# Four graph layers on one core: layer two's two gather stages joined, normalizing moved into the projections, division moved into the output loop

## The chip, the cores and the metric

One core of one Trainium2 chip runs the whole program in one launch. The metric is device microseconds of an execution. The engines are TensorE (PE, matmuls; PEld is its weight load), VectorE (DVE), ScalarE (ACT), GpSimd (POOL) and SyncE (SP, which issues transfers). They share the on-chip memory SBUF (128 partitions) and the accumulation memory PSUM; the large tables lie in HBM.

## The reference

There are 6250 nodes with 256 float32 features each and 100000 edges, given as `src`, `dst` (sorted by `dst`) and two edge types. Four residual layers follow one another:

```python
for layer in (L0, L1, L2, L3):
    h = relu((x - mean(x)) / sqrt(var(x) + 1e-5))       # by node
    x = x + layer(h)

# L0: two SAGE convolutions: mean over a node's edges of h[src] @ w_l, plus h @ w_r + b
# L1: for each of 8 relations a table h @ W[r].T; 8 heads; weights are a softmax over a
#     node's edges of leaky_relu(src score + dst score); the weighted sum of h_src
# L2: support = h @ weight;  w = alpha[edge_type_11]
#     out = segment_sum(w * support[src], dst) + segment_sum(w * support[dst], src) + bias
#     (the edges are walked in both directions)
# L3: as L1 with one table and 2 heads of 64; then relu(out + gat_bias) @ lin_W + lin_b, and relu
```

## The kernel before, in words

**Data.** x and acc stay in SBUF as 49 blocks of 128 nodes (`NB` = 49, in loops 7 x 7, `NI` and `U`). The edges are sorted twice into 832 tiles of 128 (`T`), by `dst` and by `src`; an order keeps for each tile its block (`tile_bucket`), for each block its last tile (`ends`), and for each edge its row in the block (`local`), its weight and its other node. The order by `src` is written to HBM by scatters that the stages carry along one part each: `scatter_part` issues `ASIDE[tag]` of them on POOL (L954), and layer two reads it back.

**Stages.** The program is a list of stages. Each is a `Box` of buffers and semaphores with one `nc.Block` in which every engine has its own instruction list, and each ends with a barrier of all engines. The tags name the stages and begin the names of the buffers: e0, g0, s0p, g1, s1p (layer zero), l1x, l1f, n1, l1p, l1a, l1d (one), n2, l2p, l3x, l3f, l3w, l2d, l2r, l2a (two, with layer three's weights prepared in between), n3, l3p, l3c, l3a, l3d, l3o (three).

**`normalize` (n1, n2, n3).** VectorE takes mean and variance of the 49 blocks (`statistics`, L473), ScalarE the root, VectorE the reciprocal and the shift; then ScalarE writes relu(rstd * x + shift) of each block to acc (L763).

**`project` (s0p, s1p, l2p, l3p, l3o).** For each block ScalarE copies the source to a stage of four buffers (L862), TensorE turns it by 128 columns (L873), VectorE copies it out of PSUM (L903), TensorE multiplies by the weights (L887), and VectorE's `finish` writes the result. TensorE turns block b+1 before it multiplies block b; the loop runs 7 times over 7 blocks. SP stores seven blocks when they are finished. `relation_tables` (l1p) is the same with eight relations (ScalarE's stage is L1704).

**`gather_sum` (g0, g1, l2d, l2r).** For groups of 8 tiles with four slots: VectorE stages the indices (L644) and builds one-hot matrices (weighted by the edge's weight), POOL issues one gather a tile (L569), TensorE multiplies the one-hot matrix with the rows and adds into the PSUM bank of the tile's block (L627), and when a block's last tile is summed, ScalarE empties the bank (L588) and fills it for the block four later (`RUNS` = 4). l2d fills with zeros and unpacks the second order on VectorE meanwhile; l2r fills with l2d's sums (`clear=False`). l2a then adds bias and x in two instructions (L1881, L1883).

**`attention` (l1a, l3a).** 52 steps of 16 tiles, six steps to one pass of the loop. In a step VectorE makes the scores of group k+2 (`make_scores`, which TensorE turns in `turn_scores`), finds block maxima (`find_tops`), lowers the scores of group k+1 (`lower`) and weighs the gathered rows (L1419, `weigh_rows`); ScalarE makes the weights (L1110) and empties and refills the banks (L1126, L1128); POOL gathers the rows (L1081) into the room that x has in the other stages, which is why x is parked in HBM. l1d and l3d bring x back and divide on VectorE.

**Layer three's ends.** l3c splits the destination scores into three bf16 parts (L1942 to L1948). l3d takes the reciprocal of the summed weights (L1955), multiplies, adds `gat_b` and takes the relu, all on VectorE over all blocks. l3o is a `project` with one source of 128 columns, whose `finish` adds the bias (L1973) and then relu and residual (L1976).

## Time and profile before

| what | value |
|---|---|
| median of 3 runs | 9218.67 us (9218.57 to 9220.12) |
| the profiled execution | 9228.56 us, its span 9226.8 us |
| TensorE busy | 4722.0 us (51% of the span) |
| VectorE busy | 4089.5 us (44%) |
| ScalarE busy | 1836.3 us (20%) |
| POOL busy | 6381.2 us (69%) |
| granted clock, mean | 0.765 |

The span is the profiled execution from its first to its last instruction. Busy shares are averages over stages of very different make, so a share alone does not say what a stage waits for. "issue" is time in which an engine waited for nothing that the profile shows; an engine's name with q behind it is its instruction queue. L12 is line 12 of the kernel.

### The profile page before, as it was taken

The numbers are of one execution on the slowest core, as the hardware profiler recorded it, in microseconds if no ns is written. First come the engines' busy times: TensorE is split into PE (matmuls) and PEld (weight loads), VectorE is DVE, ScalarE is ACT, GpSimd is POOL, SyncE is SP. The second block draws the span as 40 slices with busy tenths as digits, with TensorE's granted clock in tenths as the row PEclk, the third lists the DMA queues.
The fourth block names the chain that finished last, engine by engine and source line by source line (L and its number), as shares of the span: only waits on it lengthen the run. The fifth ranks groups of instructions, "written<-read, shape, count | busy, mean of one in ns | idle before, by whom it ended". The sixth has DMA issues, their size and how long they took to land. (4 is left out here: it accounts for less than half of the span.)

```text
span 9226.8 us, 124217 instructions
## 1 busy us (share of the span) xinstructions
PE 4722.0 (51%) x20884; PEld 3519.2 (38%) x20885; DVE 4089.5 (44%) x13681; ACT 1836.3 (20%) x5176; POOL 6381.2 (69%) x6566
## 2 busy tenths in 40 slices
PE   0000045554655556795666644555555555355565
PEld 0000034443544445343444423444444443345453
DVE  7785055555311113336777753222222222555554
ACT  0000000000100001214666642000000000355553
POOL 2777777776677775677777755777767776377770
PEclk9999987776877778897888876777777776555555
DMA  1001045555433333235444432333343334333332
GB/s 50 2 2 39 2 143 156 156 156 130 125 104 104 104 104 90 96 136 146 118 116 117 114 84 75 105 105 105 105 94 105 105 104 88 114 80 79 79 80 63
DMA packets 446894, 894.47 MB, mean 97 GB/s; under 512 B 148278, under 2 KB 265268, under 8 KB 439732
## 3 DMA queue, kind: packets, MB, share of 16 engines
q0 software_dynamic: 276352, 607.67, 25.9%
q1 hardware_dynamic: 170164, 282.83, 9.1%
q8 instruction: 108, 1.77, 0.1%
q14 instruction: 270, 2.21, 0.1%
HBM read 767.69 MB, written 108.83 MB: 95 GB/s over the span
## 5 line engine op out<-in xcount | busy, mean ns | idle before, releaser
L569 POOL DMA_INDIRECT g_rows<-h,g_idx x1664 | 1597.2, 960 | 546.4 <-issue 505.6
L627 PE MATMUL g_part<-g_rows,g_hot 128*128 128x257 f32 (+1 forms) x3328 | 1197.6, 537 | 888.8 <-DMA g_rows<-h,g_idx 880.6
L627 PEld LDWEIGHTS g_part<-g_rows,g_hot 128*128 128x128 f32 x3328 | 913.2, 281 | 1141.2 <-issue 939.5
L1081 POOL DMA_INDIRECT k_x<-l_rows,l3a_idx x832 | 798.6, 960 | 407.1 <-issue 236.7
L217 POOL DMA_INDIRECT rec_dst<-so_rec_ring,so_addr_ring x781 | 774.5, 992 | 385.4 <-issue 239.9
L1081 POOL DMA_INDIRECT k_x<-l_rows,l1a_idx x832 | 849.3, 1021 | 275.8 <-issue 230.6
L569 POOL DMA_INDIRECT l2r_rows<-support,l2r_idx x832 | 789.8, 949 | 277.6 <-issue 252.9
L569 POOL DMA_INDIRECT l2d_rows<-support,l2d_idx x832 | 789.9, 949 | 261.1 <-issue 252.6
L1218 PE MATMUL l1a_part<-k_x,l1a_hot 128*128 128x264 f32 x1664 | 633.9, 504 | 439.6 <-ACTq L1129 324.8
L627 PE MATMUL l2r_part<-l2r_rows,l2r_hot 128*128 128x256 f32 x1664 | 613.2, 548 | 450.4 <-DMA l2r_rows<-support,l2r_idx 447.6
L627 PE MATMUL l2d_part<-l2d_rows,l2d_hot 128*128 128x256 f32 x1664 | 602.9, 541 | 460.7 <-DMA l2d_rows<-support,l2d_idx 460.7
L1218 PE MATMUL l3a_part<-k_x,l3a_hot 128*128 128x130 f32 x1664 | 561.3, 488 | 374.0 <-DVEq L1411 225.9
L627 PEld LDWEIGHTS l2r_part<-l2r_rows,l2r_hot 128*128 128x128 f32 x1664 | 467.9, 288 | 595.7 <-issue 491.7
L627 PEld LDWEIGHTS l2d_part<-l2d_rows,l2d_hot 128*128 128x128 f32 x1664 | 460.9, 284 | 603.0 <-issue 502.3
L1218 PEld LDWEIGHTS l3a_part<-k_x,l3a_hot 128*128 128x128 f32 x1664 | 415.4, 310 | 434.9 <-issue 407.4
L1218 PEld LDWEIGHTS l1a_part<-k_x,l1a_hot 128*128 128x128 f32 x1664 | 308.0, 226 | 565.4 <-issue 549.9
L588 ACT COPY k_acc<-g_part 128x257 f32<-128x257 f32 (+1 forms) x98 | 36.6, 374 | 2066.6 <-PE g_part L627 2047.9
L1126 ACT COPY k_acc<-l1a_part x832 | 315.2, 379 | 401.1 <-issue 258.9
L644 DVE TENSOR_SCALAR g_idx<-k_rel_other 128x8 int32 (+1 forms) x104 | 19.4, 187 | 834.2 <-PE g_part L627 830.3
L644 DVE TENSOR_SCALAR l2r_idx<-l2s_other 128x8 int32 (+1 forms) x104 | 19.7, 189 | 776.9 <-PE l2r_part L627 774.8
L954 POOL DMA_INDIRECT rec_src<-l1p_records x300 | 287.7, 959 | 105.5 <-issue 96.4
L1744 PE MATMUL l1p_result<-l1t_wT,l1p_turned_sb 128*128 128x512 f32 x784 | 352.2, 603 | 14.3 <-DVE l1p_turned_sb L1758 14.3
(426 smaller groups left out, 8464.0 us busy)
## 6 DMA issues: line engine op xcount, KB each, us to landing
g_keyrow<-edge_keys SPq DMA_DIRECT2D x104, 512.0 KB, 4.1
l_rows<-l1p_out SPq DMA_DIRECT2D x49, 1056.0 KB
g_rows<-h,g_idx POOLq DMA_INDIRECT x1664, 2.8
l1a_local_row<-edge_locals SPq DMA_DIRECT2D x52, 512.0 KB
l3a_local_row<-edge_locals SPq DMA_DIRECT2D x52, 512.0 KB
k_x<-l_rows,l1a_idx POOLq DMA_INDIRECT x832
l2d_rows<-support,l2d_idx POOLq DMA_INDIRECT x832, 2.7
l2r_rows<-support,l2r_idx POOLq DMA_INDIRECT x832, 2.7
```

The costliest lines, as they stand in the source:

```text
L217: pool.indirect_dma_start(out=rec_d, out_offset=bass.IndirectOffsetOnAxis(ap=addr_ring[:, u:u + 1], axis=0), in_=rec_ring[:, u, :], in_off ...
L569: pool.indirect_dma_start(out=rows[:, j, u, 0:width], out_offset=None, in_=table, in_offset=bass.IndirectOffsetOnAxis(ap=idx[:, j, u:u + 1 ...
L588: nc.scalar.copy(acc[:, b, 0:cols], part[:, b % RUNS, 0:cols])
L627: nc.tensor.matmul(flat(part[:, bass.ds(buckets[u] % RUNS, 1), 0:cols]), hot[:, j, u, :], rows[:, j, u, 0:cols], start=False, stop=True, s ...
L644: nc.vector.tensor_scalar(idx[:, j, :], index[:, bass.ds(k * G, G)], shift, None, ALU.arith_shift_right).then_inc(staged, 1)
L954: pool.indirect_dma_start(out=c.rec_src_d, out_offset=bass.IndirectOffsetOnAxis(ap=part[:, u, 4:5], axis=0), in_=part[:, u, 0:4], in_offse ...
L1081: pool.indirect_dma_start(out=rows[:, slot * GA + u, :], out_offset=None, in_=table, in_offset=bass.IndirectOffsetOnAxis(ap=idx[:, j, u:u ...
L1126: nc.scalar.copy(row, bank)
L1218: nc.tensor.matmul(flat(part[:, bass.ds((walk[u - u0] // BANK) % BANKS, 1), 0:cols]), hot[j % 3][:, u, :], rows[:, slot * GA + u, :], star ...
L1744: last = nc.tensor.matmul(result[j][:, 0:n], turned_sb[:, u % 4, k * P:(k + 1) * P], w[:, k, :], start=(k == 0), stop=(k == 1))
```

## The change

- The stages n1, n2 and n3 go. `relation_tables` and `project` get the normalization: VectorE takes the moments at the stage's start (`measure`), ScalarE the root (`take_root`), and the instruction that copied a block to the stage becomes the one that normalizes it (`normal_row`). Their scatters of the second order (32 and 30) are spread over s0p, s1p, l1p and l2p; the total stays.
- l2d and l2r become one `gather_sum` with two passes, one for each order. The tile counts of the second order go on from the first's (`ends` from `T + 1`). VectorE adds the bias to x in seven pieces, then unpacks the second order; the banks of the first pass are filled with x, those of the second with the first pass's sums; emptying a bank of the second pass writes x, the sum over its columns (`minus_mean`) and, by a second pass over the bank, the sum of squared distances (`spread`). l2a goes, and l3p's norm uses these moments.
- l3c's split runs behind l3p's last block. In l3a (the attention with `R == 1`) VectorE makes the scores of group k+2 before it lowers group k+1, and TensorE turns them behind the twelfth tile of a step, not behind the sixteenth.
- l3d and l3o become `divided_output`: x comes in seven pieces; VectorE takes the reciprocal of the sums; ScalarE stages the two heads scaled by it; VectorE's copy out of PSUM adds `gat_b` (now one value a partition) and takes the relu; VectorE adds `lin_b`, ScalarE takes the relu, and POOL adds x. The loop over blocks is written out on all engines but TensorE.

```diff
-ASIDE = {"e0": 26, "s0p": 90, "s1p": 90, "l1x": 8, "l1f": 10, "n1": 32, "l1p": 300, "l1d": 38, "n2": 30, "l2p": 44, "l3f": 6, "l3w": 4}
+ASIDE = {"e0": 26, "s0p": 100, "s1p": 100, "l1x": 8, "l1f": 10, "l1p": 316, "l1d": 38, "l2p": 70, "l3f": 6, "l3w": 4}
...
+                    nc.vector.tensor_scalar(order.ends[:, :], bucket_end[0:1, :], float(k * T + 1), None, ALU.add)
+                    dve.drain()
+                    nc.vector.memset(order.ends[:, NB - 1:NB], (k + 1) * T + 1)
...
-def gather_sum(nc, tag, c, order, index, table, acc, width, weighted=False, count=False, clear=True, load=(), fresh=None, shift=0,
-               unpacked=None):
+def gather_sum(nc, tag, c, order, index, table, acc, width, weighted=False, count=False, load=(), fresh=None, shift=0,
+               then=None, into=None):
...
+    passes = [(order, index, shift)] + ([(then, then.other, 0)] if then else [])
...
+                for n in range(len(passes)):
+                    with nc.gpsimd.Fori(0, NH // DEEP) as g:
+                        for j in range(DEEP):
+                            hold(pool, staged, g * DEEP + (n * NH + j + 1), held)
...
+                    if into is None:
+                        row = c.zeros[:, 0:cols]
+                    elif r < NB:
+                        act.wait_ge(biased, r // U + 1)
+                        row = into.x[:, r, :]
                     else:
-                        nc.scalar.copy(part[:, b % RUNS, 0:cols], acc[:, b, 0:cols])
...
+                        row = acc[:, r - NB, 0:cols]
+                    nc.scalar.copy(part[:, r % RUNS, 0:cols], row)
...
+                runs = NB * len(passes)
...
+                for r in range(runs):
+                    n, b = divmod(r, NB)
+                    end = act.value_load(passes[n][0].ends[0:1, b:b + 1], min_val=n * T + 1, max_val=(n + 1) * T + 1)
...
-                    nc.scalar.copy(acc[:, b, 0:cols], part[:, b % RUNS, 0:cols])
+                    bank = part[:, r % RUNS, 0:cols]
+                    if n and into:
+                        nc.scalar.activation(into.x[:, b, :], bank, ACT.Copy, accum_out=into.minus_mean[:, b:b + 1])
+                        act.drain()
+                        nc.scalar.mul(into.minus_mean[:, b:b + 1], into.minus_mean[:, b:b + 1], -1.0 / D)
+                        act.drain()
+                        nc.scalar.activation(square[:, :], bank, ACT.Square, bias=into.minus_mean[:, b:b + 1],
+                                             accum_out=into.spread[:, b:b + 1])
+                    else:
+                        nc.scalar.copy(acc[:, b, 0:cols], bank)
                     act.drain()
-                    if b + RUNS < NB:
-                        fill(b + RUNS)
+                    if r + RUNS < runs:
+                        fill(r + RUNS)
                         act.drain().then_inc(emptied, 1)
...
+                for n, (by, _, _) in enumerate(passes):
+                    with nc.tensor.Fori(0, NH // DEEP) as g:
...
+                                pe.wait_ge(emptied, (buckets[u] & 63) + (n * NB + 1))
+                                nc.tensor.matmul(flat(part[:, bass.ds((buckets[u] + n * NB) % RUNS, 1), 0:cols]), hot[:, j, u, :],
+                                                 rows[:, j, u, 0:cols], start=False, stop=True,
+                                                 skip_group_check=True).then_inc(summed, 1)
...
+                for q in range(NI if then else 0):
+                    part_x = into.x[:, q * U:(q + 1) * U, :]
+                    nc.vector.tensor_tensor(part_x, part_x, into.bias[:, :].rearrange("p (o d) -> p o d", o=1)
+                                            .broadcast_to([P, U, D]), ALU.add)
+                    dve.drain().then_inc(biased, 1)
+                for q in range(PIECES if then else 0):
                     dve.wait_ge(piece_in, q * 16 + 16)
...
+                for n in range(len(passes)):
...
+                            dve.wait_ge(summed, g * (DEEP * G) + (n * T + (j + 1) * G + 1))
...
+                    for j in range(DEEP if n + 1 < len(passes) else 0):
+                        dve.wait_ge(summed, (n + 1) * T - (DEEP - 1 - j) * G + 1)
+                        stage(j, j, n + 1)
...
+def measure(nc, dve, norm):
+    rstd, shift, moments = norm.rstd, norm.shift, norm.moments
+    if moments is None:
+        statistics(nc, dve, norm.x, norm.stats, norm.mv)
+        nc.vector.tensor_scalar(rstd[:, :], norm.mv[:, :, 1], EPS, None, ALU.add)
+    else:
+        nc.vector.tensor_scalar(rstd[:, :], moments.spread[:, :], 1.0 / D, EPS, ALU.mult, ALU.add)
+    dve.drain().then_inc(norm.var_ready, 1)
+    dve.wait_ge(norm.std_ready, 1)
+    nc.vector.reciprocal(rstd[:, :], rstd[:, :])
+    dve.drain()
+    if moments is None:
+        nc.vector.scalar_tensor_tensor(out=shift[:, :], in0=norm.mv[:, :, 0], scalar=-1.0, in1=rstd[:, :],
+                                       op0=ALU.mult, op1=ALU.mult)
+    else:
+        nc.vector.tensor_tensor(shift[:, :], moments.minus_mean[:, :], rstd[:, :], ALU.mult)
+
+
+def take_root(nc, act, norm):
+    act.wait_ge(norm.var_ready, 1)
+    nc.scalar.activation(norm.rstd[:, :], norm.rstd[:, :], ACT.Sqrt)
+    act.drain().then_inc(norm.std_ready, 1)
+
+
+def normal_row(nc, norm, out, b):
+    return nc.scalar.activation(out, flat(norm.x[:, bass.ds(b, 1), :]), ACT.Relu, bias=norm.shift[:, bass.ds(b, 1)],
+                                scale=norm.rstd[:, bass.ds(b, 1)])
...
+                            if norm:
+                                normal_row(nc, norm, stage[:, u % 4, :], b).then_inc(staged, 1)
...
+                if tail:
+                    dve.drain()
+                    tail(dve)
...
-                    sum_rows(g, j, range(8, GA), *second)
-                    if comes(k + 2):
+                    sum_rows(g, j, range(8, 12), *second)
+                    if comes(k + 2) and R == 1:
+                        turn_scores(k + 2, j % 2)
+                    sum_rows(g, j, range(12, GA), *second)
...
                         find_tops(k + 1, (j + 1) % 2)
+                    if comes(k + 2) and R == 1:
+                        make_scores(g, j + 2)
+                    if comes(k + 1):
                         lower(k + 1, (j + 1) % 2)
                     if comes(k + 3):
                         make_hotT(g, j + 3)
-                    if comes(k + 2):
+                    if comes(k + 2) and R > 1:
                         make_scores(g, j + 2)
...
-                    nc.scalar.copy(stage[:, u % 4, :], flat(h[:, bass.ds(b, 1), 0:D])).then_inc(staged, 1)
+                    normal_row(nc, norm, stage[:, u % 4, :], b).then_inc(staged, 1)
...
-    normalize(nc, "n2", c, x, acc)
...
-                store=[(acc[:, :, 0:D], support_d)])
-        prepare3()
-        gather_sum(nc, "l2d", c, by_dst, by_dst.rel_other, support_d, acc, D, weighted=True, shift=3, unpacked=by_src)
-        gather_sum(nc, "l2r", c, by_src, by_src.other, support_d, acc, D, weighted=True, clear=False)
...
+                store=[(acc[:, :, 0:D], support_d)], norm=(x,))
+        prepare_weights3(nc, c, a, v)
+        v.x, v.bias = x, bias
+        gather_sum(nc, "l2d", c, by_dst, by_dst.rel_other, support_d, acc, D, weighted=True, shift=3, then=by_src, into=v)
...
-        normalize(nc, "n3", c, x, acc)
...
-        on_vector(nc, "l3c", c, [], split_near)
+        project(nc, "l3p", c, [], [w[:, 0, :], w[:, 1, :]], cols,
+                lambda dve, b, ps: nc.vector.tensor_scalar(flat(acc[:, bass.ds(b, 1), 0:cols]), ps, 1.0, None, ALU.mult),
+                store=[(acc[:, :, 0:H3 * C3], rows_d), (x, c.x_d)], norm=(x, v), tail=split_near)
...
+
+
+
+def divided_output(nc, tag, c, x, acc, rden, v, out_d):
...
+            def _(sp):
+                rows = c.x_d.rearrange("(b p) d -> p b d", p=P)
+                for i in range(NI):
+                    sp.dma_start(x[:, i * U:(i + 1) * U, :], rows[:, i * U:(i + 1) * U, :]).then_inc(x_in[i], 16)
...
+            def _(pool):
+                pool.wait_ge(ready, 1)
+                for b in range(NB):
+                    if b % U == 0:
+                        pool.wait_ge(x_in[b // U], 16)
+                    pool.wait_ge(relued, b + 1)
+                    pool.tensor_tensor(x[:, b, :], x[:, b, :], whole[:, b % 4, :], ALU.add).then_inc(finished, 1)
...
+            def _(act):
+                act.wait_ge(divided, 1)
+                act.wait_ge(ready, 1)
+                for b in range(NB + 3):
+                    if b < NB:
+                        act.wait_ge(copied, b + (U - 2))
+                        for hd in range(H3):
+                            nc.scalar.activation(stage[:, b % U % 4, hd * D3:(hd + 1) * D3], acc[:, b, hd * C3:hd * C3 + D3],
+                                                 ACT.Copy, scale=rden[:, b, hd:hd + 1]).then_inc(staged, 1)
+                    if b >= 3:
+                        act.wait_ge(biased, b + 2)
+                        nc.scalar.activation(whole[:, (b - 3) % 4, :], whole[:, (b - 3) % 4, :], ACT.Relu).then_inc(relued, 1)
...
+                def turn(b, u):
+                    pe.wait_ge(staged, b * H3 + H3)
+                    pe.wait_ge(copied, b + (U if u == 0 else U - 1))
+                    nc.tensor.transpose(turned[u % 2][:, 0:P], stage[:, u % 4, :], c.ident[:, :]).then_inc(turns, 1)
...
+                        pe.wait_ge(copied, b + U + 1)
+                        pe.wait_ge(biased, b + (4 if u == 0 else 3))
+                        nc.tensor.matmul(result[u % 2][:, 0:D], turned_sb[:, u % 4, :], v.lin[:, :],
+                                         start=True, stop=True).then_inc(product, 1)
...
+                m = acc[:, :, 0:H3 * C3].rearrange("p b (h c) -> p b h c", h=H3)
+                nc.vector.tensor_scalar(rden[:, :, :], m[:, :, :, D3], 1e-30, None, ALU.max)
...
+                nc.vector.reciprocal(rden[:, :, :], rden[:, :, :])
+                dve.drain().then_inc(divided, 1)
+                dve.sem_inc(copied, U)
+                dve.sem_inc(biased, 4)
+                dve.drain().then_inc(ready, 1)
+
+                def copy_turned(b, u):
+                    dve.wait_ge(turns, b + 1)
+                    nc.vector.tensor_scalar(turned_sb[:, u % 4, :], turned[u % 2][:, 0:P], v.gat_b[:, 0:1], 0.0,
+                                            ALU.add, ALU.max).then_inc(copied, 1)
+
+                copy_turned(0, 0)
+                for b in range(NB):
+                    u = b % U
+                    if b + 1 < NB and u + 1 < U:
+                        copy_turned(b + 1, u + 1)
+                    dve.wait_ge(product, b + 1)
+                    if b >= 4:
+                        dve.wait_ge(finished, b - 3)
+                    nc.vector.tensor_tensor(whole[:, b % 4, :], result[u % 2][:, 0:D], v.lin_b[:, :], ALU.add).then_inc(biased, 1)
+                    if b + 1 < NB and u + 1 == U:
+                        copy_turned(b + 1, 0)
```

## Rows read from the trace of the kernel before

**Rows 1.** Timeline, end of s1p: start, length, instruction, idle before and releaser

```profile
3646.23 0.96 POOL L954 DMA_INDIRECT rec_src<-s1p_records  x1 [0.30 <-issue]
...
3664.38 0.35 SPq L949 DMA_DIRECT2D l1x_records<-todo  x1
```

**Rows 2.** Timeline, n1 to l1p

```profile
3709.51 16.11 DVE L473 BATCH_NORM_STATS2 n_stats<-k_x  x49 [1.43 <-PEq L72]
...
3730.80 24.18 ACT L763 ACTIVATE k_acc<-k_x,n_shift,n_rstd  x49 [1.18 <-DVEq L749]
...
3756.51 0.71 ACT L1704 COPY l1p_stage<-k_acc 128x256 f32 x2 [1.53 <-DVEq L1754]
```

**Rows 3.** Timeline, start of l1a

```profile
4156.55 0.07 DVE L1268 MEMSET l1a_ahead<- 128x8 f32 x1 [5.11 <-PEq L72]
```

**Rows 4.** Timeline, n2 to l2p

```profile
5545.74 0.95 POOL L954 DMA_INDIRECT rec_src<-n_records  x1 [8.02 <-DMA n_records<-todo]
...
5564.71 24.17 ACT L763 ACTIVATE k_acc<-k_x,n_shift,n_rstd  x49 [1.20 <-DVEq L749]
...
5595.75 0.42 ACT L862 ACTIVATE l2p_stage<-k_acc 128x256 f32 x1 [6.87 <-DVEq L899]
...
5664.57 0.37 SPq L796 DMA_DIRECT2D l3x_raw<-in_L_gnn_W_dram  x1
```

**Rows 5.** Timeline, end of l3w

```profile
5685.82 0.96 POOL L954 DMA_INDIRECT rec_src<-l3w_records  x1 [0.30 <-issue]
...
5689.14 0.33 SPq L547 DMA_DIRECT2D l2d_records<-rec_src  x1
```

**Rows 6.** Timeline, start of l2d

```profile
5694.60 1.04 POOL L569 DMA_INDIRECT l2d_rows<-support,l2d_idx  x1 [7.82 <-DVE l2d_idx L644]
...
5707.73 0.79 PE L627 MATMUL l2d_part<-l2d_rows,l2d_hot 128*128 128x256 f32 x1 [14.17 <-DMA l2d_rows<-support,l2d_idx]
...
5716.89 0.39 DVE L644 TENSOR_SCALAR l2d_idx<-k_rel_other 128x8 int32 x1 [0.43 <-issue]
```

**Rows 7.** Timeline of POOL, l2d to l2r

```profile
6736.79 0.94 POOL L569 DMA_INDIRECT l2d_rows<-support,l2d_idx  x1 [0.30 <-issue]
...
6762.06 1.03 POOL L569 DMA_INDIRECT l2r_rows<-support,l2r_idx  x1 [24.33 <-DVE l2r_idx L644]
```

**Rows 8.** Timeline, l2a to l3p

```profile
7825.90 13.22 DVE L1881 TENSOR_TENSOR k_acc<-k_acc,l_bias 128x12544 f32<-128x12544 f32 x1 [49.50 <-PEq L72]
...
7900.10 1.03 ACT L862 ACTIVATE l3p_stage<-k_acc 128x256 f32 x3 [1.17 <-DVEq L899]
```

**Rows 9.** Timeline of VectorE and of POOL, l1d

```profile
5504.35 13.71 DVE L1851 TENSOR_TENSOR k_acc<-k_acc,l_rden 128x1568 f32<-128x1568 f32 x8
...
5507.27 1.40 POOL L954 DMA_INDIRECT rec_src<-l1d_records  x1 [0.31 <-issue]
```

**Rows 10.** Timeline of VectorE, l3c to l3a

```profile
7955.01 0.21 DVE L1942 CAST l_near<-k_acc 128x98 bf16<-128x98 f32 x1 [6.73 <-PEq L72]
...
7956.97 0.06 DVE L1268 MEMSET l3a_ahead<- 128x2 f32 x1 [0.74 <-PEq L72]
```

**Rows 11.** Waits, 8060 to 9060 us: waiter <- waited for: us, times, longest

```profile
DVE k_x L1419 <- ACT k_x L1110: 269.4, 48, 6.7
...
ACT k_acc L1126 <- issue: 257.7, 480, 3.6
```

**Rows 12.** Timeline, end of l3a, l3d and l3o

```profile
9097.24 0.27 ACT L1128 COPY l3a_part<-k_zeros 128x130 f32 x1
...
9118.94 0.32 DVE L1955 TENSOR_SCALAR l_rden<-k_acc 128x98 f32<-128x98 f32 x1 [45.23 <-DMA k_x<-x_parked]
...
9138.70 0.51 ACT L862 ACTIVATE l3o_stage<-k_acc 128x128 f32 x2 [41.18 <-DVEq L899]
...
9218.57 0.42 DVE L1976 SCALAR_TENSOR_TENSOR k_x<-l_relu,k_x 128x256 f32 x1 [0.17 <-issue]
```

**Rows 13.** Windows, l3o: us, PE PEld DVE ACT POOL busy, PEclk, DMA, GB/s

```profile
9165.00:9180.00 15.00, 12.73 (x29) 6.63 (x27) 9.95 (x29) 2.67 (x9) 0.00 (x0) 0.50 0.23 79
```

## Prediction: what bounds each stage, the change part by part, and the sum

> **What bounds the kernel now.** The program is a string of stages, each closed by a barrier, so a stage is worth only what its last wait makes it. The chain that ended last reaches back only into the output stage here; the stages were therefore read one by one in the timeline, first where POOL stands idle, then what the stage after it starts with. Three kinds are found. Stages with a row gather or scatter for each step are as long as POOL's issue: 0.94 us and 0.30 us between, 1.25 us for a gather, nothing else waited for [rows 7]. Table stages (s0p, s1p, l1p, l2p, l3p) are as long as the loop over 49 node blocks, with POOL's scatters of the second edge order beside them. Between these lie stages in which one engine works alone and all others wait: n1, n2, l2a, n3, l3c, l3d. The change takes most of the third kind away, so the sum goes by those and not by busy shares.
>
> **Ten more scatters in s0p and s1p.** In s1p the last of 90 starts at 3646.2, 0.96 us and 0.30 us of gap, and the next stage starts at 3664.4 [rows 1]. Ten more at 1.26 us end at 3660; with the 2.4 us that l3w needs from the end of its last scatter to the next stage [rows 5] that is 3662.4, before the stage's end. The table loop hides them: 0, at most +2.
>
> **n1 into l1p.** The first normalized row follows 21.3 us after the statistics start, 49 rows take 24.2 us, and l1p's first staged row comes at 3756.5 [rows 2]. Afterwards that staging instruction is itself the normalized row: it can go at 3730.8 plus some 0.5 us for the signal. Normalizing (0.49 us a row) takes the place of a copy and TensorE's loop has room for it. POOL now issues 316 scatters from a few us behind the stage's start, say 3713: at 1.26 us they end near 4111, plus 2.4 us. Today the next stage begins at 4156.6 [rows 3], and 25 us earlier is 4131, so POOL stays hidden by some 17 us. **-25** (-24 to -26).
>
> **n2 into l2p.** The same move brings the first staged row from 5595.75 to about 5565.2, -30.5, and would bring the end from 5664.6 to 5634. But POOL now issues 70 scatters from 5545.7: 70 at 1.264 us end at 5634.2, and with 2.4 us behind them the next stage starts at 5636.6 [rows 4, 5]. So here POOL becomes the limit. **-28** (-26 to -30.5).
>
> **Layer two's two gather stages made one.** Between the last gather of l2d and the first of l2r POOL stands still for 24.3 us, of which 0.30 us is its ordinary gap [rows 7]. In the joined stage VectorE stages the second order's indices when the same slot is summed as in any step, so POOL goes on: -24. Against it stand three additions. (1) VectorE adds the bias to x in seven pieces behind the first four index groups; the whole add is 13.2 us [rows 8]. ScalarE may fill the banks only behind the first piece, some 2 us; the first sum starts at 5707.7, 14 us behind the previous work [rows 6], which covers it. The unpacking of the second order moves 13.5 us back, and the next index group from 5716.9 to about 5731; POOL has four groups in hand, 40 us from 5694.6 [rows 6], so that is covered too, with only some 4 us to spare. If this cover were gone, each us late is a us lost. (2) These adds read two operands of SBUF. Beside such work POOL's scatter takes 1.40 us and not 0.96 [rows 9]: about eight instructions at +0.44 and one worse at the start, +4, and here POOL is the limit. (3) The last run ends with three ScalarE operations in place of one, about +1; the other 48 have some 20 us of idle ScalarE before them. **-19** (-14 to -22).
>
> **l2a and n3.** From the start of l2a to the first staged row of l3p 74.2 us pass [rows 8]: two adds of 13.2 us, statistics, 49 normalized rows, two barriers. Both adds and the rows' 24.2 us go, and the sums and squares are taken run by run in the gather stage. What stays before the first row is a root, a reciprocal, a product and the signals: of n1's 21.3 us, 16.1 us are the statistics proper, so at most 5.2 us stay. I take 3. **-71** (-69 to -73).
>
> **l3c, and staging in l3p.** The split of the near scores runs at 7955.0 after a barrier, and l3a starts at 7957.0 [rows 10]; behind the last block it runs while the last store is under way. -2, and about +0.5 for the heavier staging. **-1.5** (-2 to +2).
>
> **l3a's new order.** VectorE makes the scores of group k+2 before it lowers group k+1, and TensorE turns them four tiles sooner. In a stretch of 1000 us, 48 steps of 20.8 us, VectorE waits 269.4 us, 5.6 us in each step, for ScalarE's weights, which stand in ScalarE's queue behind the emptying of eight banks; ScalarE's own gaps before an emptying are 257.7 us that the trace puts down to its issue, 0.54 us each [rows 11]. Its queue is the limit, it is not changed, and the 5.6 us take up the scores' wait for TensorE. **0** (-10 to +15).
>
> **l3d.** VectorE's division waits until x is back, and the first block is staged at 9138.7 [rows 12]. Afterwards x comes in seven pieces which only POOL waits for; ScalarE's first scaled block needs the sums' reciprocal alone. l3a ends at about 9097.5; a barrier, 0.3 and 0.8 us and signals later is 9100. **-38.5** (-36 to -39).
>
> **The output loop.** It takes 79.9 us from the first staged to the last finished block, 1.63 us each [rows 12]. In a stretch at granted clock 0.50 (the level of 1.2 GHz) TensorE has 12.73 us in 29 instructions, three a block: 1.32 us a block; VectorE 1.03 us; and the rest is turns that the two give each other [rows 13]. VectorE loses its second operation and the waits after both. ScalarE gets two scalings (at most the 0.30 us each of today's staging, 2.67 us in 9, which has twice the columns) and a relu (at most the 0.49 us of a normalized row): 1.1 us. POOL gets an add of 128x256 that no row of the trace shows; from below it is VectorE's 0.42 us for the same tile [rows 12], from above I take 2 us, beyond twice the 0.96 us of its scatter. I put it near the lower end, as one pass over 256 columns, and the pace at 1.2 us between ScalarE's and TensorE's. 49 of them, six restarts of TensorE's loop at some 0.8 us and 3 us of filling are 66 us: **-14** (from -24 at 1.1 us to +18 if POOL took 2 us).
>
> A rule speaks against this part: the Trainium skill, GPSIMD Engine Reference, section 3.1, measures a two-input add on POOL at 1.96 times VectorE's time and calls VectorE the right engine for it. By that the add is an estimated 0.8 us, which no run here shows yet; it stays under ScalarE's 1.1 us, so by it the sum keeps its -14 and rival A below could come from TensorE alone.
>
> **The sum.** -25 - 28 - 19 - 71 - 1.5 + 0 - 38.5 - 14 = -197. The profiled execution took 9228.56 us (span 9226.8), so it becomes 9031.6; the median of the runs is 9.9 us lower, and 9218.67 - 197 = **9021.7 us**, -2.1%. What a measurement can tell from no change is about 0.2%, 18 us.
>
> **Rivals.** *A, the output loop gains nothing:* POOL's add or TensorE's slow clock holds a block at 1.6 us. For it: TensorE alone needs 1.32 us at this clock, and POOL has never done this here. Against: its idle gaps go. 9021.7 + 14 = 9036. *B, joining does not close the gap:* POOL still stops at the pass boundary, because staging, bank or index comes late there, or stops at the start because the bias adds eat the 4 us to spare; then the 24 us come back: 9046. Against: four slots and four banks are in hand. *C, the new order shortens l3a:* if a twelfth of ScalarE's 257.7 us of gaps is in truth waiting for TensorE, which then sums sooner, 20 us more go: 9002. Against: the label of those gaps [rows 11]. *D, slower:* the scores' wait for TensorE pushes the lowering of group k+1 behind ScalarE's weighing in each of 52 steps of l3a. To end slower by 0.2% it must eat 197 + 18 us, 4.1 us a step, and the 5.6 us of cover first: a delay of 9.7 us in each step, and it costs nothing below 5.6 us. At 10 us: 9218.67 - 197 + 52 x 4.4 = 9250. Nothing in the steps points to a delay beyond 2 us.
>
> **How the numbers follow.** Forecast 0.62, A 0.18, B 0.10, C 0.07, D 0.02, and 0.01 for several small losses that leave it near 9218. The range takes in C at 9002, A and B, and a few us of the unknown bounds: 8997 to 9048. Faster 0.97, same 0.01, slower 0.02.
>
> **What would show it.** Right: POOL's gathers pass from one order to the other at their 1.25 us, with some eight slow ones at the start; l2p ends with POOL's scatters while the block loop is done some us sooner; under 6 us from layer two's last sum to l3p's first staged row; l3a within 10 us of today's length; ScalarE's first scaling in the output some 3 us behind l3a. Wrong would make it: a second gap of POOL inside layer two, POOL's add above 1.3 us, a longer step in l3a, or l1p ending with POOL.

## The result and the profile after

The changed kernel takes 9071.02 us (median of 4 runs, 9069.05 to 9071.95) against 9219.4 us: a ratio of 0.9836 (95% interval 0.9823 to 0.9848), 148 us less. The forecast was 9021.7 us, 197 less, with a range from 8997 to 9048. It is faster, as forecast, by three quarters of the amount.

The two profiled executions stand 158 us apart (spans of 9226.8 and 9068.7 us; that of the kernel before is 9 us above its median). Cut at the first instruction of each stage, this is where they differ; the last column belongs to an experiment told below, beside a run of the kernel before on another chip.

| from stage to stage | forecast | changed kernel | changed, no add on POOL |
|---|---|---|---|
| so (edges sorted) | 0 | +5.2 | +0.8 |
| g0, e0 | 0 | +10.4 | -1.9 |
| s0p | 0 | +5.8 | +4.2 |
| g1 | 0 | +6.9 | -1.0 |
| s1p | 0 | +8.6 | +4.8 |
| l1x, l1f | 0 | -0.1 | -0.5 |
| n1, l1p | -25 | -24.1 | -25.7 |
| l1a | 0 | +12.7 | +9.9 |
| l1d | 0 | 0 | +1.0 |
| n2, l2p | -28 | -22.4 | -23.6 |
| l3x, l3f, l3w | 0 | +0.8 | +0.2 |
| layer two's sums, l2a, n3, l3p, l3c | -91.5 | -83.2 | -91.8 |
| l3a, l3d | -38.5 | -44.8 | -44.1 |
| output, to the end | -14 | -33.8 | -30.6 |
| sum | -197 | -158 | -198 |

Of the parts that the change was meant to shorten, l2p and layer two's stages fall short of the forecast by 5.6 and 8.3 us, and the output goes 20 us beyond it. Most of the loss lies in stages whose instructions are the same in both kernels, but for ten more scatters each in s0p and s1p. The timeline of the changed kernel, at the places that answer [rows 2], [rows 3], [rows 4], [rows 8] and [rows 12]:

```profile
3767.73 1.09 ACT L789 ACTIVATE l1p_stage<-k_x,l1p_shift,l1p_rstd 128x256 f32 x2 [1.37 <-DVEq L1792]
...
4169.19 0.07 DVE L1300 MEMSET l1a_ahead<- 128x8 f32 x1 [6.66 <-PEq L72]
...
5658.69 0.97 POOL L983 DMA_INDIRECT rec_src<-l2p_records  x1 [0.30 <-issue]
...
5667.51 0.38 SPq L814 DMA_DIRECT2D l3x_raw<-in_L_gnn_W_dram  x1
...
7820.94 0.19 ACT L604 ACTIVATION_READ_ACCUMULATOR l2d_square<-l2d_part,w_minus_mean 128x1 f32 x1
...
7823.69 1.58 ACT L789 ACTIVATE l3p_stage<-k_x,l3p_shift,l3p_rstd 128x256 f32 x3 [1.19 <-DVEq L925]
...
9011.51 0.27 ACT L1157 COPY l3a_part<-k_zeros 128x130 f32 x1
...
9014.40 2.20 ACT L2025 ACTIVATE l3o_stage<-k_acc,l_rden 128x64 f32<-128x64 f32 x8 [2.62 <-DVEq L2059]
```

From layer two's last sum to l3p's first normalized row it is 2.6 us, where 74.2 us lay between l2a's start and l3p's first staged row in [rows 8]. From l3a's last emptied bank to the first scaled block it is 2.6 us, where [rows 12] show 41.2. Behind l2p's last scatter, though, 7.9 us pass before the next stage, not the 2.4 us that the forecast took from [rows 5].

In layer two POOL passes from one order to the other without a stop. The timeline of POOL, at the start of the stage and around gather 833, the first of the second order (at 6753.47 us):

```profile
5702.39 0.95 POOL L573 DMA_INDIRECT l2d_rows<-support,l2d_idx  x1 [0.30 <-DVE l2d_idx L665]
...
5706.19 2.66 POOL L573 DMA_INDIRECT l2d_rows<-support,l2d_idx  x1 [0.30 <-issue]
5709.15 1.83 POOL L573 DMA_INDIRECT l2d_rows<-support,l2d_idx  x1 [0.30 <-issue]
...
6752.21 0.95 POOL L573 DMA_INDIRECT l2d_rows<-support,l2d_idx  x1 [0.30 <-issue]
6753.47 0.95 POOL L573 DMA_INDIRECT l2d_rows<-support,l2d_idx  x1 [0.30 <-issue]
```

The gap of 24.33 us in [rows 7] is gone. Beside VectorE's bias adds one gather takes 2.66 us and six take 1.83 to 1.84, some 7 us over 0.95 each, where the forecast said 4. The Trainium skill, GPSIMD Engine Reference, section 8, says that POOL shares its SBUF interfaces with VectorE, and names contention with VectorE's instructions that have two inputs in SBUF; the trace agrees, with 0.9 us for each.

The output: the busy time by group, and the windows of 18 and 15 us in the loop (PE, PEld, DVE, ACT, POOL busy, then the granted clock, the share of the transfer engines and GB/s):

```profile
L2015 POOL TENSOR_TENSOR k_x<-k_x,l3o_whole 128x256 f32<-128x256 f32 x49 | 35.5, 726 | 83.4 <-ACT l3o_whole L2029 81.5
L2047 PE MATMUL l3o_result<-w_lin,l3o_turned_sb 128*128 128x256 f32 x98 | 34.0, 434 | 3.9 <-DVE l3o_turned_sb L2063 3.7
L2025 ACT ACTIVATE l3o_stage<-k_acc,l_rden 128x64 f32<-128x64 f32 x98 | 27.8, 333 | 2.7 <-DVEq L2059 2.6
L2074 DVE TENSOR_TENSOR l3o_whole<-l3o_result,w_lin_b 128x256 f32<-128x256 f32 x49 | 20.8, 424 | 10.8 <-PE l3o_result L2047 8.9
...
L2036 PE MATMUL l3o_turned<-k_ident,l3o_stage 128*128 128x128 f32 x49 | 15.3, 321 | 16.8 <-ACT l3o_stage L2025 16.8
```

```profile
9022.00:9040.00 18.00, 16.17 (x63) 8.89 (x62) 13.86 (x42) 16.51 (x63) 14.99 (x21) 1.00 1.09 361
9040.00:9055.00 15.00, 13.30 (x53) 7.60 (x52) 11.18 (x35) 13.46 (x51) 12.57 (x18) 1.00 0.37 127
```

The loop takes 46.45 us from the first staged to the last finished block, 0.95 us each. In these two windows TensorE, ScalarE and POOL are all over 80% busy and the granted clock is 1.00, the level of 2.4 GHz; [rows 13] show 0.50. Over the whole loop it is 0.94, where the kernel before, profiled again, has 0.65. POOL's add takes 0.726 us.

### The profile page after: what moved, and what is told of

Read it like the earlier page. It is cut to its first block and busy times, and to the rows that moved or that the text cites. A ratio compares the mean times of both kernels' runs of the same rounds, so it can differ in the third digit from the quotient of the medians.

```text
span 9068.7 us, 123548 instructions
## 1 busy us (share of the span) xinstructions
PE 4697.6 (52%) x20876; PEld 3508.6 (39%) x20877; DVE 4011.0 (44%) x13532; ACT 1857.8 (20%) x5323; POOL 6476.7 (71%) x6615
## 5 line engine op out<-in xcount | busy, mean ns | idle before, releaser
L573 POOL DMA_INDIRECT l2d_rows<-support,l2d_idx x1664 | 1595.8, 959 | 514.8 <-issue 506.2
L647 PE MATMUL l2d_part<-l2d_rows,l2d_hot 128*128 128x256 f32 x3328 | 1213.3, 544 | 908.8 <-DMA l2d_rows<-support,l2d_idx 905.9
L647 PEld LDWEIGHTS l2d_part<-l2d_rows,l2d_hot 128*128 128x128 f32 x3328 | 928.6, 286 | 1193.9 <-issue 990.9
L665 DVE TENSOR_SCALAR l2d_idx<-l2s_other 128x8 int32 (+1 forms) x104 | 20.3, 195 | 807.6 <-PE l2d_part L647 807.6
L665 DVE TENSOR_SCALAR l2d_idx<-k_rel_other 128x8 int32 (+1 forms) x104 | 20.9, 201 | 759.6 <-PE l2d_part L647 755.2
L1157 ACT COPY l1a_part<-k_zeros 128x264 f32 x832 | 318.3, 383 | 57.4 <-issue 1.0
```

What stands on the lines that cost most here:

```text
L573: pool.indirect_dma_start(out=rows[:, j, u, 0:width], out_offset=None, in_=table, in_offset=bass.IndirectOffsetOnAxis(ap=idx[:, j, u:u + 1 ...
L647: nc.tensor.matmul(flat(part[:, bass.ds((buckets[u] + n * NB) % RUNS, 1), 0:cols]), hot[:, j, u, :], rows[:, j, u, 0:cols], start=False, s ...
L665: nc.vector.tensor_scalar(idx[:, j, :], index[:, bass.ds(k * G, G)], shift, None, ALU.arith_shift_right).then_inc(staged, 1)
L1157: nc.scalar.copy(bank, c.zeros[:, 0:cols])
```

## Where the loss sits: POOL's step

A scatter's step is the time from its start to the start of the next. The scatters of l1p are the same instruction in both kernels and wait for nothing. From the first to the 113th, 112 steps, in POOL's timeline of the changed kernel:

```profile
3750.85 0.97 POOL L983 DMA_INDIRECT rec_src<-l1p_records  x1 [11.39 <-DMA l1p_records<-todo]
...
3893.26 0.97 POOL L983 DMA_INDIRECT rec_src<-l1p_records  x1 [0.31 <-issue]
3899.14 0.97 POOL L983 DMA_INDIRECT rec_src<-l1p_records  x1 [4.92 <-issue]
```

142.41 / 112 = 1.2716 us. The kernel before, profiled again:

```profile
3762.67 0.96 POOL L954 DMA_INDIRECT rec_src<-l1p_records  x1 [9.02 <-DMA l1p_records<-todo]
...
3904.14 0.96 POOL L954 DMA_INDIRECT rec_src<-l1p_records  x1 [0.30 <-issue]
```

141.47 / 112 = 1.2631 us. POOL issues 782 such scatters in so, 782 of the second order and six times 832 gathers, 6556 in all. Here a scatter's step is 0.0085 us longer, and the median step of the gathers in g0 goes from 1.251 to 1.258 us. l3a is left out, since its row in the table is the same with the longer and the shorter step (-44.8 and -44.1): 1564 by 0.0085 and 4160 by 0.007 us are an estimated 42 us. The theory to test was that the new output makes this step longer everywhere; the rivals, that the chip or the execution sets it, or that another edit does. The step over these 112 scatters (112 steps between the same two rows), and the median times, for all kernels that follow; an ordinary instruction is one that is neither a gather nor a scatter; the kernels with the same time of before ran on one chip beside it:

| kernel | ordinary instructions of POOL in the output, l3d or l3o | step, us | time, us | before, same chip | ratio (interval) |
|---|---|---|---|---|---|
| r_before | none | 1.2631 | 9221.99 | 9221.41 | 1.0001 (0.9991 to 1.0011) |
| e_scatter | none | 1.2626 | 9231.38 | 9221.41 | 1.0011 (1.0001 to 1.0020) |
| r_after | 49 adds | 1.2717 | 9071.9 | 9221.41 | 0.9838 (0.9824 to 0.9851) |
| e_out | 49 adds | 1.2716 | 9192.25 | 9221.41 | 0.9968 (0.9955 to 0.9981) |
| e_noadd | none | 1.2631 | 9026.96 | 9219.76 | 0.9790 (0.9776 to 0.9803) |
| e_oneadd | 1 add | 1.2719 | 9260.77 | 9219.76 | 1.0044 (1.0029 to 1.0060) |
| e_share | 49 adds | 1.2715 | 9098.62 | 9219.76 | 0.9868 (0.9852 to 0.9883) |
| e_order | 49 adds | 1.2722 | 9070.02 | 9219.76 | 0.9837 (0.9824 to 0.9851) |
| e_noiota | none | 1.2623 | 9237.06 | 9234.33 | 1.0003 (0.9993 to 1.0013) |
| e_onecopy | 1 copy | 1.2715 | 9269.61 | 9234.33 | 1.0039 (1.0025 to 1.0053) |
| e_pad | none | 1.2627 | 9027.54 | 9234.33 | 0.9779 (0.9762 to 0.9795) |
| v_bal | none | 1.2646 | 9031.39 | 9234.33 | 0.9783 (0.9766 to 0.9799) |
| e_onefill | 1 fill | 1.2627 | 9223.66 | 9222.16 | 1.0001 (0.9992 to 1.0010) |
| e_twokinds | 1 add, 1 copy | 1.2632 | 9224.01 | 9222.16 | 1.0001 (0.9992 to 1.0011) |
| r_noadd | none | 1.2625 | 9028.81 | 9222.16 | 0.9790 (0.9775 to 0.9805) |
| v_best | none | 1.2628 | 9003.25 | 9222.16 | 0.9761 (0.9748 to 0.9774) |
| e_twoadds | 2 adds | 1.2743 | 9273.1 | 9229.76 | 1.0048 (1.0031 to 1.0065) |
| e_aftercopy | 49 adds, 1 copy | 1.2649 | 9036.81 | 9229.76 | 0.9792 (0.9776 to 0.9808) |

## Experiments: the chip, the scatters, the output alone

**r_after and r_before**: both kernels again, unchanged.

> The changed kernel again. In its profile POOL's step from one row gather to the next is 1.258 us, in the profile of before 1.252, and the step of its scatters 1.272 against 1.264, also in the first stages, whose instructions are the same. Theory 1 (the chip or the execution sets this): here both kernels run on one chip, so their profiles show the same step; some 5900 gathers and scatters by 0.006 to 0.008 us are 35 to 45 us that are no part of the change, and on a chip with one step for both the difference is 150 to 195 us. Theory 2 (the changed program sets it): this kernel keeps 1.258 and before keeps 1.252, and the difference stays at about 148 us.

> The kernel before, profiled on the same chip as the changed one. Theory 1 (the chip or the execution sets POOL's step): the same step as the changed kernel shows in this call, 1.252 or 1.258 in both. Theory 2 (the program sets it): 1.252 here whatever the changed kernel shows. The time is that of before by either, within 0.2%.

On one chip the changed kernel has 1.2717 and the one before 1.2631, and the difference stays at 150 us. The program sets the step. Chip and execution move it less: the kernel before has 1.2642 in its first profile, and the step differs by under 0.003 us among the fast kernels of the table, and among the slow ones.

**e_scatter**, the kernel before with ten more scatters in s0p and in s1p:

```diff
-"s0p": 90, "s1p": 90, "l1x": 8, "l1f": 10, "n1": 32,
+"s0p": 100, "s1p": 100, "l1x": 8, "l1f": 10, "n1": 12,
```

> The kernel before with 100 scatters in place of 90 in s0p and in s1p, and 12 in place of 32 in n1. The prediction's step said that POOL is done 2.4 us after its last scatter, so that ten more stay hidden: 0, at most +2. Theory now: behind the last scatter POOL drains 0.082 us for each scatter of the stage, and each of the two stages ends some 5.5 to 6 us later, +11 to +12 us in all; n1 gets no longer, since its normalization is longer than 32 scatters and their drain.

+10.0 us. Its timeline at the end of s1p, the last scatter and the next stage:

```profile
3663.20 0.96 POOL L954 DMA_INDIRECT rec_src<-s1p_records  x1 [0.31 <-issue]
...
3674.42 0.34 SPq L949 DMA_DIRECT2D l1x_records<-todo  x1
```

10.3 us lie between the end of the last scatter and the next stage. What fills them is a drain that stands in POOL's queue at the end of a stage. The view of one line's instructions (duration in ns, least, median and most; first and last start), for the kernel before at the ends of s1p (90 scatters), l2p (44) and l3w (4):

```profile
L827 POOLq DRAIN  x1: 7403/7403/7403, 3648.5 to 3648.5; - x1
...
L827 POOLq DRAIN  x1: 3652/3652/3652, 5648.4 to 5648.4; - x1
...
L1790 POOLq DRAIN  x1: 380/380/380, 5688.1 to 5688.1; - x1
```

and for the changed kernel at the ends of s1p (100), l2p (70) and l1p (316):

```profile
L847 POOLq DRAIN  x1: 8215/8215/8215, 3692.2 to 3692.2; - x1
...
L847 POOLq DRAIN  x1: 5776/5776/5776, 5661.0 to 5661.0; - x1
...
L1716 POOLq DRAIN  x1: 7404/7404/7404, 4161.0 to 4161.0; - x1
```

From 4 scatters to 100 that is (8215 - 380) / 96 = 82 ns for each. 316 scatters drain as long as 90: in l1p POOL stops for some 3 to 5 us behind the 113th (4.92 us in the rows of l1p above) and behind the 226th, and the drain counts from there, 316 - 226 = 90. So a stage that POOL ends pays 1.26 + 0.08 us for a scatter, and the 2.4 us of l3w are those of four.

The stops and the drain also make POOL the end of l1p in the changed kernel: its drain of 7.4 us ends at 4168.4, and SyncE is through with the stores at 4167.0:

```profile
L1716 SPq DRAIN  x1: 7/7/7, 4167.0 to 4167.0; - x1
```

In e_noadd, told below, POOL's drain there ends at 4136.0 and SyncE's wait for the stores at 4139.2, so with the shorter step the stores end the stage.

**e_out**, the kernel before with the new output alone (`divided_output`, and gat_b as one value a partition).

> The kernel before with the new output alone: l3d goes, and l3o divides, scales, and adds on POOL. The prediction's terms: -38.5 and -14, together -52.5 us. Theory now, from the changed kernel's profile: -38.5 for l3d and -33 for the loop, since ScalarE's scalings take 0.33 us, POOL's add 0.73 us, and the granted clock in the loop is 1.00 where it was 0.50 to 0.76: -72 us. Rival: the loop is that short only because the new attention order in l3a leaves TensorE in another state; then -52 here and a granted clock near 0.5.

Only -29 us. The output itself does what the second theory said: from l3a's end to the first staged block 2.6 us, then 47.1 us, to the end of the program 71 us less than in r_before. The other 42 us are given back in the stages before it, where the step is 1.2716. The rival on the clock falls, since the loop is as short as in the changed kernel and the granted clock over it is 0.93.

## Experiments: what lengthens the step

**e_noadd**, the changed kernel with the output's work spread over ScalarE and VectorE:

```diff
-                    pool.tensor_tensor(x[:, b, :], x[:, b, :], whole[:, b % 4, :], ALU.add).then_inc(finished, 1)
...
+                        nc.scalar.activation(turned_sb[:, u % 4, :], turned[u % 2][:, 0:P], ACT.Relu,
+                                             bias=v.gat_b[:, 0:1]).then_inc(copied, 1)
...
+                    nc.vector.scalar_tensor_tensor(out=x[:, b, :], in0=whole[:, b % 4, :], scalar=0.0, in1=x[:, b, :],
+                                                   op0=ALU.max, op1=ALU.add).then_inc(finished, 1)
```

> The changed kernel without any add on POOL: in the output ScalarE copies the turned block out of PSUM with gat_b and relu, VectorE adds lin_b and then takes relu and residual in one operation. With the new output alone POOL's step from gather to gather was 1.258 us from the first stage on, and without it 1.251 on the same chip. Theory 1 (a TENSOR_TENSOR on POOL anywhere in the program slows its gathers and scatters everywhere): the step is back at 1.251, some 5900 steps by 0.007 us are -40 us, the loop itself gets 0 to 10 us longer (ScalarE about 1.0 us a block): 9030 to 9045 us. Theory 2 (the output's length, semaphores or transfers do it): the step stays at 1.258 and the time is 9071 to 9085 us.

9026.96 us, 45 less than the changed kernel; the step is back at 1.2631 and the loop 48.5 us.

**e_oneadd** and **e_onecopy**, the kernel before with one instruction more, which the output's l3d does not need:

```diff
+                    pool.tensor_tensor(c.spare[:, :], c.diff[:, 0:1], c.diff[:, 0:1], ALU.add)   # e_oneadd
...
+                    pool.tensor_copy(c.spare[:, :], c.diff[:, 0:1])   # e_onecopy
```

> The kernel before with one add of 128x1 on POOL in l3d, where POOL has nothing else to do; its result is not used. Theory 1 (that the program has such an add slows POOL's gathers and scatters everywhere): the step is 1.258 us in all stages, also in those long before the add, and the time is 35 to 45 us longer than before, 9255 to 9265 us. Theory 2 (it is the number of adds, or the rest of the new output): the step stays 1.251 and the time stays at 9221 us.

> The kernel before with one copy of 128x1 on POOL in l3d, in place of the one add of the earlier run, which took 41 us. Theory A (any further kind of instruction in POOL's program slows its gathers and scatters): +35 to +45 us, 9255 to 9265 us. Theory B (it is the add, or what an add with two inputs brings with it): 9221 us, step 1.251.

+41 and +35 us. POOL's timeline of e_oneadd, with the first and the 113th scatter of l1p and the add:

```profile
3781.57 0.96 POOL L954 DMA_INDIRECT rec_src<-l1p_records  x1 [9.07 <-DMA l1p_records<-todo]
...
3924.02 0.97 POOL L954 DMA_INDIRECT rec_src<-l1p_records  x1 [0.30 <-issue]
...
9131.22 0.19 POOL L1796 TENSOR_TENSOR l_spare<-k_diff 128x1 f32<-128x1 f32 x1 [79.02 <-ACTq L1790]
```

An instruction of 0.19 us at 9131 us has made 112 steps at 3781 us 0.98 us longer. It is not the time of the instruction and nothing that it does to its neighbours; it stands in the program.

**e_noiota**, the kernel before with POOL's six index patterns made on VectorE and one row sent through HBM.

> The kernel before with its six index patterns made on VectorE (doubling copies, and one row sent through HBM and back for the partition's number), so that POOL's program holds gathers and scatters and the four small fills at its start, and no index pattern. Theory A (each further kind of instruction in POOL's program slows every gather and scatter): one kind less, the step falls from 1.251 to some 1.245 us, some 5900 steps are -35 to -45 us, and the detour at the start costs about +5: 9180 to 9190 us. Theory B (index patterns cost the others nothing, the two-input add is special): step 1.251, 9222 to 9228 us.

Step 1.2623, no gain: the patterns cost the scatters nothing. Theory A falls.

**e_onefill**, with `pool.memset(c.spare[:, :], 0.0)` in place of the add, and **e_twokinds**, with the add and then the copy.

> The kernel before with one fill (a memset) of 128x1 on POOL in l3d, in place of the one add (+41 us) or copy (+35 us). POOL's program begins with four such fills in every kernel. Theory 1 (a kind of instruction that POOL's program has already adds nothing; a new kind does): step 1.251, the time of before within 0.2%. Theory 2 (any ordinary instruction behind the first gathers slows them): step 1.258, +35 to +45 us.

> The kernel before with one add and one copy of 128x1 on POOL in l3d. Theory 1 (each new kind of instruction in POOL's program adds its own 0.007 us to each gather and scatter): step about 1.265 us and +70 to +90 us. Theory 2 (the two bring in one thing that slows POOL once): step 1.258 and +35 to +45 us, as each alone.

The fill costs nothing, and, against both theories, neither do the add and the copy together. POOL's timeline of e_twokinds:

```profile
3757.25 0.96 POOL L954 DMA_INDIRECT rec_src<-l1p_records  x1 [9.02 <-DMA l1p_records<-todo]
...
3898.72 0.96 POOL L954 DMA_INDIRECT rec_src<-l1p_records  x1 [0.30 <-issue]
...
9094.75 0.19 POOL L1796 TENSOR_TENSOR l_spare<-k_diff 128x1 f32<-128x1 f32 x1 [87.82 <-ACTq L1790]
9094.88 0.18 POOL L1797 COPY l_spare<-k_diff 128x1 f32<-128x1 f32 x1
```

141.47 / 112 = 1.2631. So it is either the set of kinds, or an even number, or something of each program that its instructions don't show.

**e_twoadds**, two adds in the kernel before, and **e_aftercopy**, the changed kernel with one copy ahead of its 49 adds:

```diff
                 pool.wait_ge(ready, 1)
+                pool.tensor_copy(spare[:, :], c.diff[:, 0:1])
                 for b in range(NB):
```

> The kernel before with two adds of 128x1 on POOL in l3d and no copy. One add took 41 us, one copy 36 us, one add and one copy together nothing. Theory 1 (the set of kinds of instructions in POOL's program decides, add alone is a slow set, add with copy is not): as one add, step 1.258 and +35 to +45 us. Theory 2 (the number decides: one or 49 slow, two not): step 1.251 and 0. Theory 3 (each program has one of two steps for a reason that the instructions do not show, as where it is put in memory): either, with no bearing on the next run.

> The changed kernel with its 49 adds on POOL and one copy of 128x1 on POOL ahead of them. Theory 1 (the set of kinds decides): step 1.251, some 40 us less than the changed kernel, 9026 to 9034 us. Theory 2 (the number, 50 in place of 49): the same, if an even number is what is fast. Theory 3 (each program has its own step): either that or 9071 us.

Two adds are slow (+43 us), and one copy of 128x1 takes the changed kernel from 0.9836 to 0.9792 of before, some 40 us. The timeline of POOL in e_aftercopy:

```profile
3727.61 0.96 POOL L983 DMA_INDIRECT rec_src<-l1p_records  x1 [11.49 <-DMA l1p_records<-todo]
...
3869.27 0.96 POOL L983 DMA_INDIRECT rec_src<-l1p_records  x1 [0.30 <-issue]
```

The number falls. The set of kinds fits all ten programs that have ordinary instructions here: adds alone (six programs) or a copy alone (one) are slow, add and copy together (two) or a fill (one) are not; and it said beforehand what the last two would do. A step of each program's own, theory 3, is not excluded by a run, but it would have to fall this way in all ten by chance. What in the chip does this stays open. The Trainium skill, GPSIMD Engine Reference, section 2.1, says that the cores of POOL find an instruction's code in a table by its opcode, since code can be loaded at run time; no run here shows whether the 0.0085 us arise there.

## Experiments: l3a's order, l1a, and the scatters

**e_order**, the changed kernel with the attention of before.

> The changed kernel with the attention of before: in l3a VectorE lowers group k+1 before it makes the scores of k+2, and TensorE turns them behind the sixteenth tile. The prediction's step gave the new order 0 (between -10 and +15). Theory now: the changed kernel's l3a is 4.5 to 6 us shorter than that of before, and the order does it, so this kernel is 4 to 6 us longer than the changed one. Rival: the shorter l3a comes from what precedes it (no barrier and no l3c), and the order is worth 0.

9070.02 us beside 9071.9: the order is worth 0, and l3a is as short without it (1133.8 us beside 1135.9 from its first instruction to its last emptied bank; 1140.5 before). The order's part of the rival holds; that the missing barrier and l3c shorten l3a was not tried.

**e_share**, three scatters in place of two in a step of l1a (`SHARE = 3`), fewer elsewhere.

> The changed kernel with its scatters spread otherwise: three in place of two in each step of l1a (52 more), s0p and s1p 90 each as before the change, l1p 310, l2p 44. Theory now (a stage that POOL ends pays 1.27 us for each scatter and a drain of 0.082 us for each): s0p and s1p -5.5 to -6 us each, l2p -6 to -8, l1p -1: -19 to -21 us, if POOL has room in l1a (three scatters and 16 gathers are 24 us of POOL in a step of 24.4). Rival: l1a is as long as POOL's issue, and each step gets 0.5 to 1.3 us longer: +25 to +65 us in l1a, which eats it all.

+27 us: l1a gets 51 us longer, 1 us for each of its 52 steps. POOL has no room there.

**e_pad**, e_noadd with 28 wait instructions on ScalarE behind l1p's last block, which bring l1a's loop to the place in ScalarE's program that it has in the kernel before; **r_noadd** and **v_best** ran later on one chip, and v_best has the same 28.

> The changed kernel without any add on POOL (9027 us), with 28 wait instructions, which are met at once, behind l1p's last block on ScalarE, so that l1a's loop stands at the same place in ScalarE's program as in the kernel before. l1a takes 1331.6 us there and 1320.6 to 1324.3 us in the kernels that leave the program ahead of it as before. Theory (the place of the loop in ScalarE's program sets when its instructions are fetched): l1a falls to 1321 to 1325 us and the whole by 7 to 10 us. Rival (something else, as the other engines' programs or the data's places): l1a stays at 1331 to 1333 us.

> The changed kernel without any add on POOL again, as the one to compare with on the same chip: 0.979 of before, l1a 1331 to 1332 us.

By the ratios e_pad gains 0.1%, which the intervals don't tell from nothing; its l1a takes 1327.9 us, between the two theories, beside 1332.6 in e_noadd. v_bal, which ran on e_pad's chip without the waits, has 1333.4. The starts of l1a and l1d, in e_pad and then in v_bal:

```profile
4136.88 0.07 DVE L1300 MEMSET l1a_ahead<- 128x8 f32 x1 [5.30 <-PEq L72]
...
5464.77 0.33 SPq L978 DMA_DIRECT2D l1d_records<-todo  x1
```

```profile
4141.19 0.07 DVE L1300 MEMSET l1a_ahead<- 128x8 f32 x1 [5.75 <-PEq L72]
...
5474.63 0.33 SPq L978 DMA_DIRECT2D l1d_records<-todo  x1
```

**v_bal** and **v_best**, e_noadd with the scatters spread again (v_best):

```diff
-ASIDE = {"e0": 26, "s0p": 100, "s1p": 100, "l1x": 8, "l1f": 10, "l1p": 316, "l1d": 38, "l2p": 70, "l3f": 6, "l3w": 4}
+ASIDE = {"e0": 26, "s0p": 97, "s1p": 97, "l1x": 15, "l1f": 12, "l1p": 319, "l1d": 38, "l2p": 64, "l3f": 6, "l3w": 4}
```

> The changed kernel without any add on POOL (9027 us), with fewer scatters where POOL ends the stage and more where it waits: s0p 96 and s1p 96 in place of 100, l2p 64 in place of 70, and e0 31, l1x 13, l1f 12, l1p 318 in place of 26, 8, 10, 316. Theory now (1.263 us for each scatter and 0.082 us of drain): s0p -4, s1p -4 to -5, l2p -8, nothing lost where POOL had 3 to 8 us to spare: 9009 to 9013 us. By the prediction's 2.4 us behind the last scatter, whatever their count: l2p -7.5, s0p and s1p 0, 9019 us.

> The changed kernel without any add on POOL, with 28 waits ahead of l1a on ScalarE and the scatters spread again: s0p and s1p 97, l1x 15, l1f 12, l1p 319, l2p 64, e0 26. From the stages measured one by one: s0p and s1p -3.5 each, l2p -8, l1x, l1f and l1p +2: -13 us by the scatters. If the place of l1a's loop in ScalarE's program sets its length, l1a is 1325 to 1327 us beside 1331 on the same chip and the whole -18 us; if that was the chip, l1a is equal in both, and the whole -13 us.

v_bal, beside e_noadd: s0p and s1p -4.5 and -4.8 us, l2p 98.5 to 90.5 us, as the drain says; but g0 and e0, with 31 in e0, got 7 us longer, which is what five scatters cost at 1.26 + 0.08 us where POOL ends the stage, and the ratio of 0.9783 is not clear of e_noadd's. v_best leaves e0 alone: 9003.25 us, 0.9761 of before and 25.6 us less than r_noadd on the same chip, the fastest kernel of this study. The starts of l1a and l1d, in r_noadd:

```profile
4137.68 0.07 DVE L1300 MEMSET l1a_ahead<- 128x8 f32 x1 [5.29 <-PEq L72]
...
5468.26 0.33 SPq L978 DMA_DIRECT2D l1d_records<-todo  x1
```

and in v_best:

```profile
4132.95 0.07 DVE L1300 MEMSET l1a_ahead<- 128x8 f32 x1 [7.85 <-PEq L72]
...
5456.39 0.33 SPq L978 DMA_DIRECT2D l1d_records<-todo  x1
```

1330.6 and 1323.4 us, with the same instructions in l1a; the kernel before has 1323.2. v_best has other scatters too, so this pair does not single out the waits; with e_pad they take some 3 to 7 us off l1a, of the 10 to 13 that it lost. They shorten l3a as well: 1130.4 us in e_pad and 1129.4 in v_best, beside 1134.2 to 1135.1 in r_noadd, e_noadd and v_bal. The theory did not name that, and v_best gained more than the 13 or 18 us expected. That the loops' place in ScalarE's program does it is argued, not shown.

## Why the prediction was wrong

**The step that failed is the price of POOL's add.** "POOL gets an add of 128x256 that no row of the trace shows" was bounded by 0.42 and 2 us and only in its place, the output loop. There it is 0.73 us and hidden. Its price is paid elsewhere: 0.0085 us for every scatter and some 0.007 for every gather of the program, 45 us (e_noadd), +41 us for a single one (e_oneadd). The sum had nothing for it. No rival held this; the trace of before has no such instruction on POOL, so nothing in it could show the size. The page's rule that was weighed against this part, the Trainium skill, GPSIMD Engine Reference, section 3.1, gave an estimated 0.8 us, and the trace agrees nearly (0.726 us, 1.7 times the 0.424 of VectorE's add, one of whose operands lies in PSUM). It says nothing of the rest.

**Mis-sized: the end of a stage with scatters.** "the 2.4 us that l3w needs" was carried from 4 scatters to 100 and 70. Behind the last scatter POOL needs 1.3 us, 0.082 us for each scatter, and some 0.8 us for the barrier. s0p and s1p cost +4.2 and +4.8 us at the old step (forecast 0) and l2p brought -23.6 (forecast -28). The 17 us by which POOL was to stay hidden in l1p went the same way, in the two stops, the drain and the step: the changed kernel's l1p ends with POOL, 1.4 us behind the stores, which the prediction had named as a sign of being wrong.

**Mis-sized: the output loop.** -14 us was forecast and -34 came (80.3 to 46.45 us from the first staged block to the end of the last). The pace of 1.2 us lay between ScalarE's 1.1 and TensorE's 1.32 us a block at the clock of [rows 13]. In the first window of the new loop, 21 blocks at clock 1.00, TensorE is busy 16.17 / 21 = 0.77 us a block and ScalarE 16.51 / 21 = 0.79.

**Not in the sum: l1a**, +10 to +13 us, of which 28 waits ahead of it on ScalarE give some 3 to 7 back; the cause stays open. l3a's -6 us is not its new order, which was rightly put at 0.

**Right:** n1 into l1p (-24.1 and -25.7 for -25); the joined stage with l2a, n3 and l3c (-91.8 at the old step for -91.5); POOL without a stop between the orders, so rival B falls; l3d (41.2 to 2.6 us, -38.6 for -38.5). Rival A falls by the loop, C and D by e_order. That e_noadd comes to -193 us beside a forecast of -197 is partly luck: -17 in the output and -6 in l3a offset +9 in s0p and s1p, +4 in l2p and +10 in l1a.

## What to carry to other kernels

An instruction of a kind that an engine has not run before in a program is to be timed by the whole program, not by its place: here one of 0.19 us cost 41 us, and one more of another kind took it back. Where an engine's own queue ends a stage, the tail behind its last instruction should be read from a stage with as many of them, not from the shortest one. A time that moves in stages which nobody edited is a finding, and the same rows before and after (112 steps of one instruction) show it to 0.1%.

## What was not expected of the hardware

- POOL's step from scatter to scatter is 1.262 to 1.265 us or 1.2715 to 1.274 us for the whole program. With adds alone or a copy alone it was the longer one; with add and copy, with a fill, or with index patterns it was not.
- POOL drains 82 ns for each scatter at the end of a stage, seen from 4 to 100. In l1p, the stage with over 300 in a row, it stops for 3 to 5 us behind the 113th and the 226th, and the drain counts from there.
- Two attention loops of 1330 and 1134 us got some 3 to 7 and 4 to 5 us shorter when 28 wait instructions were put ahead of them on ScalarE.
- TensorE's granted clock over the output loop went from 0.65 to 0.94 with the denser loop.
